# Issuing the first two weight loads without waiting for the first tile of x

**Profile.** The page is one execution under the profiler, slowest core; times in us unless marked ns, Lnnn a source line. Parts: engine busy times, 40 slices in busy tenths (PEclk is TensorE's granted clock), DMA queues, the critical chain, the costliest instruction groups (busy, mean ns, idle before and its releaser), DMA issues.

```text
span 912.5 us, 22861 instructions; the slowest of 8 cores (910.6 to 912.5 us)
## 1 busy us (share of the span) xinstructions
PE 873.9 (96%) x8428; PEld 381.7 (42%) x8428; DVE 604.0 (66%) x785; ACT 489.5 (54%) x648; POOL 267.8 (29%) x318
## 2 busy tenths in 40 slices
PE   5989999999999999999999999999999999999984
PEld 2544444443434333333333344444444444443331
DVE  6654777778888998998998954425342633265545
ACT  2483334544333333333323268787888788877770
POOL 1122100235444334334334322012110411025434
PEclk9999999999999999999999999999999999999998
DMA  8999600011312312212213112020211732045653
GB/s 218 256 161 169 104 1 1 2 24 24 42 29 26 45 24 36 36 24 36 36 24 48 24 24 32 8 36 2 37 24 15 95 35 38 2 122 158 187 151 128
DMA packets 39596, 56.64 MB, mean 62 GB/s; under 512 B 3392, under 2 KB 23872, under 8 KB 39488
## 3 DMA queue, kind: packets, MB, share of 16 engines
q0 software_dynamic: 18336, 27.62, 21.8%
q1 hardware_dynamic: 21152, 27.55, 10.4%
HBM read 74.39 MB, written 8.39 MB: 91 GB/s over the span
## 4 chain that ended last, share of the span: by engine, by line
PE 87%; DVE 4%; issue 3%; DMA 3%; ACT 1%; POOL 0%; ACTq 0%; DVEq 0%; SPq 0%; POOLq 0%
PE PS L914 87%; DMA ring<-wu 2%; DVE LY L1377 1%; DVE hbuf L1421 1%; DMA hbuf<-x 1%; PE PS L983 0%; POOL hbuf L863 0%; ACT xnT L1523 0%; DVE LY L1367 0%; ACT L1514 0%; DVE hbuf L1432 0%; ACT pT L1601 0%; DVE LY L1369 0%; DVE qT L1379 0%; ACT pT L1544 0%
## 5 line engine op out<-in xcount | busy, mean ns | idle before, releaser
L914 PE MATMUL PS<-xnT,ring 128*128 128x512 bf16 (+1 forms) x1552 | 356.5, 378 | 5.6 <-ACT xnT L1523 2.6
L1306 DVE TENSOR_REDUCE mp<-PS 128x8 bf16<-128x1024 f32 x240 | 281.9, 1218 | 38.7 <-PE PS L914 36.6
L914 PEld LDWEIGHTS PS<-xnT,ring 128*128 128x128 bf16 x1552 | 140.5, 98 | 182.5 <-issue 34.4
L1601 ACT ACTIVATE pT<-PS 128x1024 bf16<-128x1024 f32 (+1 forms) x192 | 180.9, 994 | 51.9 <-PE PS L914 51.3
L914 PE MATMUL PS<-hbuf,ring 128*128 128x512 bf16 x768 | 187.5, 380 | 1.6 <-DVE Dc L1389 1.1
L855 POOL TENSOR_TENSOR hbuf<-pT 128x512 bf16<-128x512 bf16 x84 | 96.4, 1147 | 186.0 <-ACT pT L1544 186.0
L1541 ACT ACTIVATE pT<-PS 128x512 bf16<-128x512 f32 x96 | 57.4, 598 | 122.8 <-PE PS L914 121.4
L1544 ACT ACTIVATE pT<-PS 128x512 bf16<-128x512 f32 x96 | 57.4, 598 | 117.1 <-PE PS L914 117.1
L914 PEld LDWEIGHTS PS<-hbuf,ring 128*128 128x128 bf16 x768 | 65.2, 98 | 89.2 <-issue 28.1
L914 PE MATMUL PS<-qT,kT 32*128 32x256 bf16 (+2 forms) x1280 | 86.1, 278 | 4.1 <-DVE hbuf L1421 2.3
L1389 DVE COPY Dc<-PS 128x512 f32<-128x512 f32 x32 | 22.1, 690 | 102.1 <-PE PS L914 102.1
(11 more groups left out here) (102 smaller groups left out, 786.5 us busy)
## 6 DMA issues: line engine op xcount, KB each, us to landing
hbuf<-xT SPq DMA_DIRECT2D x32, 256.0 KB, 6.0
out<-hbuf SPq DMA_DIRECT2D x32, 256.0 KB, 3.0
ring<-wg POOLq DMA_DIRECT2D x24, 256.0 KB, 4.2
ring<-wu POOLq DMA_DIRECT2D x24, 256.0 KB, 4.3
hbuf<-wqkv POOLq DMA_DIRECT2D x24, 256.0 KB, 13.7
ring<-wd POOLq DMA_DIRECT2D x24, 256.0 KB, 5.1
hbuf<-x SPq DMA_DIRECT2D x8, 512.0 KB, 11.9
vS<-x SPq DMA_DIRECT2D x8, 512.0 KB, 14.5
```

What stands on the lines that cost most here:

```text
L914: return pe.matmul(out, lhsT, rhs, start=start, stop=stop, skip_group_check=True)
L1306: ve.tensor_reduce(block_max[:, 2 * hp:2 * hp + 2, at:at + 4], pair(k).rearrange("p (h b k) -> p h b k", h=2, b=4), AX.X, ALU.max).then_in ...
L1601: sc.activation(probs(n)[:, hp * 1024:(hp + 1) * 1024].rearrange("p (h q) -> p h q", h=2)[:, :, 0:N], PS[:, b * 512:(b + 2) * 512].rearran ...
```

**Old kernel.**

| what | value |
| --- | --- |
| median of 3 runs | 914.07 us (913.52 to 914.5) |
| the profiled execution's own time | 914.06 us |
| its span, slowest core | 912.5 us |
| spans of the 8 cores | 910.6 to 912.5 us |
| TensorE busy | 873.9 us, 96% |
| VectorE busy | 604.0 us, 66% |
| ScalarE busy | 489.5 us, 54% |
| GpSimd busy | 267.8 us, 29% |
| share of the last chain on TensorE | 87% |
| share of the last chain on DMA | 3% |

**Computes.**

```python
xn = layernorm(x)                       # x: 8 x 2048 x 1024, float32
# attention, 16 heads, latent size 32, causal
q, k, v = split(xn @ c_attn_w.T + c_attn_b)
q_lat, k_lat, v_lat = rope(q @ q2l_w.T), rope(k @ kv2l_w.T), v @ kv2l_w.T
att = softmax(causal((q_lat @ wqk_w.T) @ k_lat.T * 32 ** -0.5))
s = ((att @ v_lat) @ l2o_w.T) @ cproj_w.T + cproj_b
# gated feed-forward, hidden size 3072, integer weights scaled by 1/127
gate, up = xn @ wg.T, xn @ wu.T
g = silu((silu(gate) * up) @ wd.T)
out = x + s * g
```

**Modification.** One wait is taken out of GpSimd's program. The first two weight loads, gate 0 and up 0, are issued right behind the load of the identity matrix. The waits of the later loads stay as they are.

```diff
-            po.wait_ge(x_in[0], 16)
             weight(0)
             weight(1)
             po.wait_ge(x_in[2], 16)
```

**Outcome.** Change in run time: +0.21%.

| | before | after |
| --- | --- | --- |
| median of 10 runs each, us | 914.13 | 916.89 |
| profiled execution, own time, us | 914.06 | 917.25 |
| its spans by core, us | 910.6 to 912.5 | 912.2 to 915.7 |
| granted clock by core, mean of the span | 0.993 to 0.996 | 0.991 to 0.994 |

The ratio after to before is 1.0021, with a 95% interval of 1.0012 to 1.0030: slower by 0.0021 x 914.07 = 1.9 us. The ratio leaves out disturbed executions, two of the ten of the kernel after among them (1064.4 and 1072.2 us), and it is what counts here; the medians lie 2.8 us apart as they stand and 2.5 us without those two.

The account below looks back on a forecast made before the run. The prediction took the opening 28 us as bound by loads, with DMA engines nearly full; after the saved wait and absorbed slip about 0.5 us stays: 914.07 + 0.5 = 914.6 us, between 913.3 and 916.3 us.

Parts of the forecast that it names:

- The third tile lands 1.2 to 1.7 us later: Opening: 3.8 us of weight DMA work share the engines with x's first three tiles, delaying the third by 1.2 to 1.7 us.
- The saved wait of 0.82 us for the first weight: Opening, TensorE at 17.70 us: its 0.82 us wait for the first gate weight is what the change can give at once.
- The first gate matmuls start 0.4 to 0.9 us later: Matmuls at 17.70 us: statistics, scaling and transposes slip with the third tile; start 0.4 to 0.9 us later, net of 0.82 us.
- The fourth weight lands no later, which frees at most 0.4 us: Fourth weight load, landed at 28.35 us: issued later behind a shorter queue, lands no later, can free at most 0.4 us.
- The eighth tile lands when it did, and VectorE's wait of 0.93 us for it swallows most of the slip; about 0.5 us stays: At 27.25 us: DMA total unchanged, VectorE's wait absorbs most slip; about 0.5 us stays through ScalarE's copies, reaching the end.
- The way to the slow side: Opening: the weights may push the third tile back by 3.5 us and leave 2.5 us at the end, 916.6 us.

**Why the forecast was right in direction and range, and where its sum was wrong.**

The forecast was 914.6 us (913.3 to 916.3), slower by 0.5 us; measured was a ratio of 1.0021, or 916.0 us, slower by 1.9 us. So the direction was right and the range held the time, but the slowdown is nearly four times the one that was forecast, and the range held it by 0.3 us: the ratio's interval (1.0012 to 1.0030) reaches 916.8 us, and the plain median of the kernel after is 916.9 us, both beyond 916.3 us. The forecast gave 0.74 to a change within 0.2% and 0.20 to slower by more; the ratio lies just past that bound, and its interval takes in both sides.

The main cause: the two weights issued before the first tile share busy DMA engines with the first three tiles of x, whose landing everything in the opening waits for. The third tile landed at 13.47 us instead of 11.71 us in the median core. With both weights still issued before the first tile was there, at 4.5 and 5.0 us, but only an eighth of their bytes, it landed at 11.65 us and the kernel took 0.9993 of the time before (0.9984 to 1.0003). About half of the 1.9 us is this lateness; the other half is a TensorE clock that fell on some cores in the longer wait that it caused.

- **The third tile lands 1.2 to 1.7 us later.** Right in mechanism; measured was 1.76 us in the median core and 1.71 us on the core from which it was estimated, just above the upper end. The Trainium skill, "DMA: Bandwidth & Descriptors", section "Issuing engines are not separate DMA queues", says that DMAs started by sync and by gpsimd run on the same 16 DMA engines and interleave. The traces agree: SyncE's tile came later by 1.76 us because GpSimd had issued more ahead of it.
- **The saved wait of 0.82 us for the first weight.** It was read on one core. Over eight cores, the way from the first transposes to the long matmuls took 19.81 to 21.30 us before, 20.5 us in the median, and 19.8 us after where the clock held: 0.7 us, so the size held up, in the median. But four cores had waited for no early weight, and core 2, the slowest after, was one of them: it had next to nothing to gain.
- **The first gate matmuls start 0.4 to 0.9 us later.** Missed: from 17.70 to 18.75 us on the core from which it was estimated, 1.05 us later, and from 17.09 to 18.95 us in the median core, 1.9 us.
- **The fourth weight lands no later, which frees at most 0.4 us.** Right: on core 1, the slowest before, it landed near 26.5 us instead of 28.35 us, and the wait of 0.38 us for it was gone.
- **The eighth tile lands when it did, and VectorE's wait of 0.93 us for it swallows most of the slip; about 0.5 us stays.** The landing is right, 27.55 and 27.50 us. VectorE's slip was indeed swallowed: it reached the eighth tile at 27.87 us instead of 27.40 us, 0.5 us later in the median core (the wait at that tile stood on one core only; six others had waited 0.6 to 2.0 us for the sixth). But this is the step that failed, because VectorE was not what set the pace. From the first transposes to the long matmuls TensorE's stream took 19.8 to 20.0 us on all cores but one, before and after, on which the clock held and no weight was late: it is in order, and what it waits for in between are ScalarE's copies of its own transposes, not VectorE or a tile. The one exception is core 3 before: there VectorE had waited 0.82 and 1.40 us for the fifth and the sixth tile, TensorE 0.27 us for VectorE, and the way took 20.61 us. Whatever the first transposes lose is lost there, less the saved waits for weights: 1.8 us later at the transposes, 1.4 us later at the long matmuls (34.55 and 35.98 us). The core on which the sum was made, the slowest before, did lose only 0.2 us, mostly because it had waited 1.2 us for weights, more than any other; core 2 lost 3.8 us. The time is that of the slowest of eight, and after the change that is another core.
- **The clock was not in the sum.** With the third tile late TensorE idled 2.04 to 3.23 us ahead of the first transposes instead of 0.55 to 1.90 us, and on the three cores that idled longest the granted clock fell to its lower level (0.57 to 0.67 between 16 and 20 us), which cost them another 1.1 to 1.4 us on the way to the long matmuls. With ten more filler matmuls in that gap the clock held between 16 and 20 us on all cores of the profile, and the slowest core took 913.3 us on average instead of 914.2 us (912.3 us before the change). The Trainium skill, "TensorE: Matmul & The Clock Gate", section "HAM oscillation — how this bites in real kernels", describes the same pattern, a wait for DMA after which the next matmuls start at the lower clock; on three of the eight cores these rows agree, and on the other five, which idled 2.04 to 2.33 us, the clock held.
- **The way to the slow side** (third tile 3.5 us late, 2.5 us at the end) comes close to what happened on core 2, the slowest after: its third tile came 3.0 us later. That case is the wrong one to treat as a tail when eight cores draw from it.

What stays open: how much of the higher share of cores with a lower clock between 44 and 54 us (all eight in the profiled execution after, six of eight before, and again six of eight when the kernel after was profiled a second time) belongs to the change. The same holds for the clock that fell near 882 us on core 5 and near 836 us on core 6, which were the second and third longest: the second profile of the kernel after has no such fall, and the one of the kernel before with fewer filler matmuls has one. No run held these stages alone fixed.

**What to carry to other kernels.**

A wait ahead of a load can be what keeps it off the DMA engines while the loads that are needed first land; before such a wait is taken out, look at whether the DMA engines are idle in that stretch, not at whether the queue is. Follow a slip along the engine that is in order and dense, not along the one that has slack, and do it on every core: a wait found on the slowest core may be absent on the others, and the slowest core after the change may be another. If a change lengthens an idle time of TensorE, add what a fallen clock costs in the next stage, or fill the gap with matmuls.

**What the runs showed of the hardware.**

- With the engines full, a weight load's landing came some 8 to 16 us after its issue, and a small load was hardly faster: on cores 1 and 2 loads that write 32 KB took 9.8 to 11.9 us, those of 256 KB in the same run 8.4 to 12.8 us, 8.6 to 13.8 us in the kernel after and up to 15.9 us in the kernel before.
- The granted clock fell behind idle times that differed from run to run. In the kernel before with 12 filler matmuls instead of 19 ahead of the first transposes, 1.71 us of idle time was followed by a fall and 1.84 us on another core was not. In the kernel after, with 19, cores that idled 2.50 us and less kept the clock in one profile; with only the first weight issued early, a core that had idled 2.25 us lost it.
- Taking 7 filler matmuls away from the kernel before, with no load moved, made it slower by 0.13% (0.04% to 0.22%).
